# Loads of V and U moved behind units 2 and 4, and the weight sums of the last layer's products moved from VectorE to GpSimd

**Profiler page.** One profiled execution on the slowest core, in us unless ns is written; L12 is line 12 of the kernel. 1 busy time (PEld: TensorE's weight loads), 2 busy tenths in 40 slices (PEclk: granted clock), 3 DMA queues, 4 the chain that ended last, 5 costly groups with the idle time before them and its releaser, 6 DMA issues.

```text
span 1765.8 us, 33865 instructions; the slowest of 8 cores (1758.9 to 1765.8 us)
## 1 busy us (share of the span) xinstructions
PE 1735.3 (98%) x12324; PEld 1095.9 (62%) x12324; DVE 944.4 (53%) x1907; ACT 537.5 (30%) x1224; POOL 161.4 (9%) x295
## 2 busy tenths in 40 slices
PE   6999999999999999999999999999999998999998
PEld 5756565565777777777677777775444444444444
DVE  5057566435455655656465556556455456465445
ACT  3233343332433333333333333331111112312220
POOL 2000000000111111111111111111110000001000
PEclk9999999999999999999999999999999999999999
DMA  9947355167455565656666665676665368349404
GB/s 210 185 121 236 134 169 191 67 165 200 79 116 115 103 127 111 132 104 129 113 122 119 122 122 106 161 152 167 226 200 179 121 162 199 141 160 317 143 1 191
DMA packets 153506, 261.28 MB, mean 148 GB/s; under 512 B 41344, under 2 KB 118192, under 8 KB 139264
## 3 DMA queue, kind: packets, MB, share of 16 engines
q0 software_dynamic: 43184, 107.01, 32.3%
q1 hardware_dynamic: 107424, 135.30, 23.9%
q10 hardware_dynamic: 2736, 16.82, 2.8%
HBM read 209.83 MB, written 99.61 MB: 175 GB/s over the span
## 4 chain that ended last, share of the span: by engine, by line
PE 95%; DMA 2%; DVE 2%; issue 1%; ACT 0%; ACTq 0%; DVEq 0%; SPq 0%
PE R L1193 26%; PE R L1188 13%; PE R L1250 13%; PE R L1074 10%; PE R L1121 7%; PE R L1148 5%; PE R L1168 5%; PE p L1074 3%; PE p L1056 2%; PE p L1232 2%; PE p L1214 2%; PE p L1121 2%; DMA Bc<-w1b 2%; PE p L1168 1%; PE p L1148 1%
## 5 line engine op out<-in xcount | busy, mean ns | idle before, releaser
L1193 PE MATMUL R<-xn2T,wkS 128*128 128x384 bf16 (+1 forms) x1536 | 251.5, 317 | 0.9 <-DVE Xa L1440 0.9
L1188 PE MATMUL R<-wvS,xn2T 128*128 128x256 bf16 x2176 | 250.6, 273 | 0.0
L1193 PE MATMUL R<-xn2T,wqS 128*128 128x384 bf16 (+1 forms) x1536 | 238.0, 308 | 0.0
L1188 PEld LDWEIGHTS R<-wvS,xn2T 128*128 128x128 bf16 x2176 | 212.8, 98 | 31.4
L1250 PE MATMUL R<-Wo,Ob 128*128 128x512 bf16 x960 | 212.4, 379 | 0.0
L1074 PE MATMUL R<-xnTa,W1a 128*128 128x384 bf16 (+1 forms) x1248 | 200.6, 317 | 2.4 <-DVE xnTa L1317 1.9
L1193 PEld LDWEIGHTS R<-xn2T,wkS 128*128 128x128 bf16 x1536 | 150.2, 98 | 82.7 <-issue 1.4
L1193 PEld LDWEIGHTS R<-xn2T,wqS 128*128 128x128 bf16 x1536 | 150.2, 98 | 74.5
L1489 DVE CAST ost<-p 128x256 bf16<-128x256 f32 x128 | 53.9, 421 | 238.3 <-PE p L1214 237.4
L1250 PEld LDWEIGHTS R<-Wo,Ob 128*128 128x128 bf16 x960 | 93.1, 98 | 108.0
L1074 PEld LDWEIGHTS R<-xnTa,W1a 128*128 128x128 bf16 x1248 | 117.1, 97 | 64.9 <-issue 2.8
(11 more groups left out here) (167 smaller groups left out, 1964.1 us busy)
## 6 DMA issues: line engine op xcount, KB each, us to landing
pd<-Pb SPq DMA_DIRECT2D x64, 384.0 KB, 3.3
PTs<-pd SPq DMA_DIRECT2D x256, 96.0 KB, 3.4
x1d<-Xa SPq DMA_DIRECT2D x16, 1024.0 KB, 3.9
Xc<-x1d POOLq DMA_DIRECT2D x32, 512.0 KB, 6.5
x2d<-Xc SPq DMA_DIRECT2D x16, 1024.0 KB, 5.9
Bc<-w1b ACTq DMA_DIRECT2D x16, 1024.0 KB, 8.2
Xc<-x2d POOLq DMA_DIRECT2D x16, 1024.0 KB, 11.0
y<-Xc SPq DMA_DIRECT2D x15, 1024.0 KB, 4.2
```

Of the source, the lines that this page charges most:

```text
L1188: ins = e.matmul(bank(i)[:, 0:256], xn2T[g][:, c * sw + k * 128: c * sw + (k + 1) * 128], ws[:, c * 256:(c + 1) * 256], start=(c == 0), st ...
L1193: ins = e.matmul(bank(i)[:, 0:w], ws[:, c * 256 + k * 128: c * 256 + (k + 1) * 128], xn2T[g][:, c * sw: c * sw + w], start=(c == 0), stop= ...
```

**Timings so far.**

| | us |
|---|---|
| three timed executions | 1767.14, 1935.08, 2104.23 |
| the profiled execution: its own time, its span | 1767.31, 1765.8 |
| spans of the 8 cores | 1758.9 to 1765.8, clock 0.997 to 0.999 |
| TensorE busy | 1735.3 (98%) |
| VectorE, ScalarE, GpSimd busy | 944.4, 537.5, 161.4 |
| last FFN: start of the first product of units 0 to 3 | 1436.7, 1449.0, 1462.2, 1478.8 |
| start of the first product of unit 8 | 1603.6 |
| V load, U load: issue to landing | 25.6, 41.5 |

**Reference program.**

```python
def ffn(x, U, V, W1, b1, W2, b2):
    h = relu(x @ W1 + b1)                              # [.., 2048]
    alpha = softmax(h @ W2 + b2)                       # 8 experts
    return einsum('bsk,bskd->bsd', alpha, U_k @ (V_k @ x))   # rank 64 per expert
def attn(x, Wq, Wk, Wv, Wo):                           # 16 heads of 128
    # softmax over blocks of 64 with |bi - bj| <= 2
    return (softmax(q @ k.T / sqrt(128) + mask) @ v) @ Wo
x = x + 0.5 * ffn(layernorm(x), ...)
x = x + attn(layernorm(x), ...)
x = x + 0.5 * ffn(layernorm(x), ...)                   # the "last layer" here
```

**Modification.** The V load is issued behind unit 2 and the U load behind unit 4, each after the last product (3) of that unit; before they stood behind units 1 and 2 in GpSimd's list, with a wait for the last attention product only. The four sums of a weight slab are written into GpSimd's program, with the same operands and waits, and taken out of VectorE's; TensorE waits for the new signal.

```diff
@@ schedule()
         unit_c(0, k, more)
-        if k == 1:
-            go(("load_v",))
         if k == 2:
-            go(("load_u",))
+            go(("load_v", (0, k, 3)))
+        if k == 4:
+            go(("load_u", (0, k, 3)))
@@ gpsimd(e)
+            elif kind == "tsum":
+                _, n, i = st
+                raw, ts = Bc[n % 3], Tc[n % 2]
+                b11, b21 = raw[:, 0:1024], raw[:, 1024:2048]
+                b12, b22 = raw[:, 2048:3072], raw[:, 3072:4096]
+                gp.wait_ge(S(f"slab_loaded{n % 3}"), n)
+                if n >= 2:
+                    gp.wait_ge(S("pe_prod"), ((n - 2) // 8, (n - 2) % 8, 3))
+                elif i == 1:
+                    gp.wait_ge(S("x2_stored4"), 9)
+                    if n == 1:
+                        gp.wait_ge(S("pe_wo"), (NQ - 1, LAST_CG[3]))
+                if i == 1:
+                    ins = e.tensor_sub(ts[1][:, :], b12, b11)
+                elif i == 3:
+                    gp.wait_ge(S("pool_t"), (n, 1))
+                    ins = e.tensor_sub(b12, b22, b12)
+                elif i == 2:
+                    gp.wait_ge(S("pool_t"), (n, 1))
+                    ins = e.tensor_sub(ts[2][:, :], b22,
+                                       ts[1][:, :])
+                else:
+                    gp.wait_ge(S("pool_t"), (n, 2))
+                    ins = e.tensor_sub(ts[4][:, :], b21,
+                                       ts[2][:, :])
+                ins.then_inc(*S("pool_t").mark((n, i)))
             elif kind == "load_v":
                 gp.wait_ge(S("pe_wo"), (NQ - 1, LAST_CG[3]))
+                gp.wait_ge(S("pe_prod"), st[1])
                 e.dma_start(Vc[:, :], dvf[:, :]).then_inc(*S("v_loaded_c").mark(0, 16))
             elif kind == "load_u":
+                gp.wait_ge(S("pe_prod"), st[1])
                 e.dma_start(Uc[:, :], duf[:, :]).then_inc(*S("u_loaded_c").mark(0, 16))
@@ tensor(e), product p of unit n
-                    pe.wait_ge(S("dve_t"), (n, 2))       # p == 6; the same for 7, 5, 4
+                    pe.wait_ge(S("pool_t"), (n, 2))
@@ vector(e)
-            elif kind == "tsum":
-                ...                                      # the same four subtractions
```

More of the change, by code:

```diff
@@ L1022, in gpsimd @@
                         *S(f"xc_loaded{s}").mark((kind, t), 16))
+            elif kind == "tsum":
[24 more added lines that the diff above has]
+                ins.then_inc(*S("pool_t").mark((n, i)))
             elif kind == "load_v":
                 gp.wait_ge(S("pe_wo"), (NQ - 1, LAST_CG[3]))
-                e.dma_start(Vc[:, :], dvf[:, :]).then_inc(
-                    *S("v_loaded_c").mark(0, 16))
+                gp.wait_ge(S("pe_prod"), st[1])
+                e.dma_start(Vc[:, :], dvf[:, :]).then_inc(*S("v_loaded_c").mark(0, 16))
             elif kind == "load_u":
-                e.dma_start(Uc[:, :], duf[:, :]).then_inc(
-                    *S("u_loaded_c").mark(0, 16))
+                gp.wait_ge(S("pe_prod"), st[1])
+                e.dma_start(Uc[:, :], duf[:, :]).then_inc(*S("u_loaded_c").mark(0, 16))
     def tensor(e):
@@ L1109, in tensor @@
                     pe.wait_ge(S("dve_s"), (sb, 3))
-                    pe.wait_ge(S("dve_t"), (n, 3))
+                    pe.wait_ge(S("pool_t"), (n, 3))
                     pe.wait_ge(S("dve_sum"), (sb, k, "u2"))
                 elif p == 5:
-                    pe.wait_ge(S("dve_t"), (n, 1))
+                    pe.wait_ge(S("pool_t"), (n, 1))
                 elif p == 4:
-                    pe.wait_ge(S("dve_t"), (n, 4))
+                    pe.wait_ge(S("pool_t"), (n, 4))
                     pe.wait_ge(S("dve_sum"), (sb, k, "u3"))
```

**Outcome.** Run time went up by 1.0%.

The changed kernel took 1785.92 us (median of 5 runs) against 1768.94 us before; the ratio is 1.0104, interval 1.009 to 1.0119, so 1% slower. The time lies above the stated range. (Both sets hold single executions above 1900 us in which the chip was disturbed; they are left out of the ratios.)

A forecast was written before the change was run, and what follows sets the result against it. The prediction took TensorE to bound the kernel almost everywhere, at full clock. From 1767.3 us it took 5 us of regained waits and added 2 us of new waiting in unit 0: about 1764 us, range 1757 to 1778.

The forecast's parts named there:

- The later loads take back 5 of the 6.2 us of waits: TensorE's six waits between units 1 and 5 of the last layer: loading V and U later regains 5 of 6.2 us.
- A subtraction on GpSimd takes 1.4 to 2.4 us: Weight sums on GpSimd: twice to three and a half times VectorE's 684 ns; four fit a 12.4 us unit up to 3.1 us each.
- Unit 0 has no lead: Unit 0's sums start near 1434 us, against 1438.5 us for product 6: 0 to 3 us of new waiting, say 2.
- The steady state is hidden, and only unit 0 pays: Last layer's units: at 1.4 to 2.4 us per GpSimd subtraction the steady state is hidden; only unit 0 has no lead.
- The other side: GpSimd and VectorE hold each other up, 16 units stretch by 2.5 us each, about 1805 us; slower by over 2%: 0.11.
- The other form of that possibility: GpSimd takes more than 3.1 us per subtraction, 16 units stretch by 2.5 us each, about 1805 us; slower by over 2%: 0.11.
- VectorE's 44 us less of work pay nothing: VectorE loses 64 subtractions of 0.684 us, 44 us, but TensorE does not wait for it elsewhere, so no gain.

**Why the prediction was wrong.**

The forecast was 1764 us, with about 2 us of new waiting; measured was 1785.92 us. In the last layer the kernel works through 16 units of seven products; each unit needs one weight slab and four sums of its quarters, and its third product waits for ScalarE's copy of the first, p1b. The change has two halves. The later loads of V and U gain what they should; moving the weight sums from VectorE to GpSimd costs more than three times as much, and that is the main cause of the outcome: with the sums moved alone the kernel took 1788.84 us against 1769.15 us (ratio 1.0109), with the loads moved alone 1763.35 us (ratio 0.9969). The sums cost that much because some of them start late or collide with VectorE's work, not because their rate is too low.

- The later loads take back 5 of the 6.2 us of waits behind late weight slabs: held for the loads by themselves. Waits in the last FFN fell from 6.2 to 1.5 us, the time by 5.8 us. But it does not add to the other half, and the likely reason is that on GpSimd the load of V queues behind the sums: with the sums moved alone it was issued 22 us later anyway (1459.2 against 1437.4 us).
- A subtraction on GpSimd takes 1.4 to 2.4 us, and four fit into a unit of 12.4 us: held. No row priced it, so the size was a guess with a wide range. One takes 2.12 us, and where nothing interferes the units of 12.5 us keep their length.
- Unit 0 has no lead and waits about 2 us: held, 1.6 us on the slowest core.
- The steady state is hidden, and only unit 0 pays: this is the step that failed. It compared rates, four sums against one unit, and took for granted that each set starts when its unit's slot opens. Three things break that, each shown by a run:
  - GpSimd works its list in order, and ahead of the sums for unit 9 stood the load of a row tile that waits for a store of the output. The sums started at 1627.0 us, after the unit itself, and TensorE waited 6.8 us. With four such loads moved behind unit 8 the wait vanished and the kernel took 1777.05 us, 8.9 us less.
  - VectorE's layernorm scalings and GpSimd's sums hold each other up: 4.90 and 3.65 us for a pair beside GpSimd's sums, 1.54 us without. They stand ahead of p1b, and TensorE waited 3.8 and 2.5 us for it. With the sums of units 3 to 5 on VectorE again, on top of the moved loads, the pairs took 1.53 us and the kernel 1767.32 us, 9.7 us less.
  - A slab that lands late leaves VectorE's short chain (2.1 us for three sums) enough time and GpSimd's (6.6 us) not: TensorE waited 2.0 us in unit 7, whose slab is loaded behind U and takes 21 us. With all sums on VectorE and a slab as late (19.5 us), or with the sums on GpSimd and U loaded earlier, unit 7 had no wait. With the sums of units 0 and 7 on VectorE as well, both their waits were gone and the ratio to the kernel before went from 0.999 to 0.997 (the intervals overlap a little).
- A wait was also priced at its own length alone, and it costs more. Behind waits of 3.8 and 6.8 us the granted clock was 0.50, and eight matmuls took 3.57 us in place of 1.89. Waits grew by 10.9 us, the last layer on the slowest core by 18.9.
- The other side had been named, GpSimd and VectorE holding each other up, but spread as 2.5 us over all 16 units. TensorE pays for it in two units only, where VectorE's scalings run; VectorE's sums from PSUM keep their 0.69 us beside GpSimd. The other form of that possibility, a subtraction of more than 3.1 us, did not come.
- VectorE's 44 us less of work pay nothing: nothing in the runs speaks against it. With 44 of the 64 subtractions on GpSimd, placed where they do little harm, the ratio is 0.997, the same as with all of them on VectorE.

What stays open: whether the sums that are left on GpSimd cost anything, when those of units 0, 3, 4, 5 and 7 are back on VectorE and the four loads are moved. That kernel (1765.12 us) has one new wait of 1.2 us, behind a sum of VectorE with two SBUF inputs that took 4.51 us beside GpSimd's and 2.28 without; the ratios of 0.997 and 0.9969 cannot tell the two kernels apart.

**What to carry to other kernels.**

When work moves to another engine, compare not only its rate with the room it has, but go through the new engine's list: what stands ahead of each piece, and what does that wait for? An engine that issues loads waits in them, and arithmetic put behind such a wait starts when the store has landed. Then look up which instructions of the other engine run at the same time, and ask whether it was busy time or latency that VectorE's work cost: here its work was hidden, and what counted was the latency of three sums (2.1 us, then 6.6), where they stood in the list, and what they collided with.

**What the runs showed of the hardware.**

- A GpSimd subtraction of 128x1024 bf16 takes 2.12 us, 3.1 times VectorE's 0.684 us. The Trainium skill, page "GPSIMD Engine Reference", section "Elementwise — side-by-side cycle accounting", has about 2.6 cycles per element for two inputs, which makes an estimate of 2.2 us at the 1.2 GHz of that section; the trace's 2.12 us is close. The ratio of 1.96 that it gives for fp32 is exceeded: VectorE takes 0.684 us for 1024 bf16 elements per partition here, where 512 fp32 elements with one input in PSUM take 0.69.
- Two scalings of 128x1024 fp32 to bf16 on VectorE took 4.90, 3.65 and 5.49 us beside GpSimd's sums and 1.53 us alone; GpSimd's own sums went from 2.12 to 2.56 us beside them. VectorE's sum of the activation operands (128x4096 bf16, two SBUF inputs) took 2.28 us alone and 3.13 to 4.51 us beside GpSimd's sums, of which one took 4.00 us.
- A wait of 3.77 us of TensorE was followed by a granted clock of 0.50, and cost 1.7 us more in the next eight matmuls; behind a wait of 1.64 us they took their usual 1.89.
- The load of V (2 MB in SBUF) took 25.6 us and that of U 41.5 us when issued together; apart, 17 to 20 us and 19 to 21 us.
